# Rounding expert matrices memory to memory beside the attention

**Profile.** One profiled execution on the slowest core, in us unless ns is written; L12 is line 12 of the kernel. 1 busy time (PEld: TensorE's weight loads), 2 busy tenths in 40 slices (PEclk: granted clock), 3 DMA queues, 4 the chain that ended last, 5 costly groups with the idle time before them and its releaser, 6 DMA issues.

```text
span 1125.6 us, 20995 instructions; the slowest of 8 cores (1101.5 to 1125.6 us)
## 1 busy us (share of the span) xinstructions
PE 975.4 (87%) x6352; PEld 524.4 (47%) x6471; DVE 503.8 (45%) x1186; ACT 529.3 (47%) x877; POOL 317.1 (28%) x423
## 2 busy tenths in 40 slices
PE   3988979899989999979912799999999999999990
PEld 1455545556555655545501344444444444444440
DVE  3566656567656767676757222020202020202353
ACT  2566656666766677668855312212121312131352
POOL 1123334444543442212100243030312121231144
PEclk9999999999998999999955799999999999999995
DMA  9986977986896676326876989999898989893893
GB/s 247 166 160 149 159 160 152 189 175 154 151 187 163 162 166 152 113 104 200 279 263 241 237 216 195 228 193 227 173 233 160 236 158 248 151 298 98 293 359 148
DMA packets 48602, 217.92 MB, mean 194 GB/s; under 512 B 6141, under 2 KB 6141, under 8 KB 39152
## 3 DMA queue, kind: packets, MB, share of 16 engines
q0 software_dynamic: 23728, 101.43, 50.7%
q1 hardware_dynamic: 24768, 115.15, 29.6%
HBM read 219.50 MB, written 67.11 MB: 255 GB/s over the span
## 4 chain that ended last, share of the span: by engine, by line
PE 68%; DMA 13%; issue 6%; DVE 5%; POOL 3%; ACT 3%; DVEq 0%; SPq 0%; POOLq 0%; ACTq 0%; another core or an unknown queue 0%
PE ps L1426 19%; PE ps L1402 19%; PE ps L518 9%; DMA w<-AR 6%; DMA AR<-w 5%; PE ps L563 4%; PE ps L1028 3%; PE ps L595 2%; PE ps L798 2%; PE ps L788 1%; PE ps L1338 1%; DVE AR L1234 1%; DMA AR<-hsT 1%; PE ps L892 1%; PE ps L939 1%
## 5 line engine op out<-in xcount | busy, mean ns | idle before, releaser
L1402 PE MATMUL ps<-AR 128*128 128x512 bf16 x1000 | 226.8, 382 | 2.8 <-ACT AR L1505 1.7
L1426 PE MATMUL ps<-AR 128*128 128x512 bf16 x969 | 217.6, 379 | 3.0 <-ACT AR L1541 1.8
L518 PE MATMUL ps<-AR 128*128 128x512 bf16 x753 | 180.0, 381 | 1.3 <-issue 0.4
L1541 ACT ACTIVATE AR<-ps 128x512 bf16<-128x512 f32 x128 | 76.1, 597 | 164.6 <-PE ps L1402 154.3
L1426 PEld LDWEIGHTS ps<-AR 128*128 128x128 bf16 x992 | 95.4, 98 | 111.6 <-issue 2.2
L1402 PEld LDWEIGHTS ps<-AR 128*128 128x128 bf16 x1024 | 93.8, 98 | 111.7 <-issue 5.0
L1505 ACT ACTIVATE AR<-ps 128x1024 bf16<-128x1024 bf16 x32 | 32.8, 1024 | 171.4 <-PE ps L1338 171.4
L518 PEld LDWEIGHTS ps<-AR 128*128 128x128 bf16 x768 | 71.8, 98 | 73.0 <-issue 3.1
L1462 DVE TENSOR_SCALAR AR<-ps,gcol 128x512 f32<-128x512 f32 x48 | 33.8, 746 | 147.4 <-PE ps L1426 147.4
L1584 POOL DMA_INDIRECT accd<-AR,idxc x24 | 38.1, 1586 | 155.3 <-DVE AR L1462 104.4
L552 DVE CAST AR<-ps 128x512 bf16<-128x512 f32 x96 | 65.8, 685 | 30.3 <-PE ps L518 30.1
(11 more groups left out here) (184 smaller groups left out, 1512.6 us busy)
## 6 DMA issues: line engine op xcount, KB each, us to landing
AR<-w POOLq DMA_DIRECT2D x56, 512.0 KB, 7.4
w<-AR SPq DMA_DIRECT2D x56, 512.0 KB, 4.3
AR<-w POOLq DMA_DIRECT2D x28, 1024.0 KB, 20.4
AR<-w SPq DMA_DIRECT2D x28, 1024.0 KB
AR<-w SPq DMA_DIRECT2D x8, 2048.0 KB, 15.6
AR<-hs SPq DMA_DIRECT2D x16, 512.0 KB, 5.9
accd<-AR SPq DMA_DIRECT2D x16, 512.0 KB, 3.2
AR<-accd SPq DMA_DIRECT2D x16, 512.0 KB, 9.3
```

The costliest lines, as they stand in the source:

```text
L518: mm = T.matmul(ps[:, 0:512], w[:, kk, 128 * (i % 2):128 * (i % 2 + 1)], g.hs_fm[b][:, 512 * kk:512 * (kk + 1)], start=(kk == 0), stop=(kk ...
L1402: mm = T.matmul(ps[:, 0:512], w1[:, kk, 128 * (m % 4):128 * (m % 4 + 1)], xe[:, KTOP * kk:KTOP * (kk + 1)], start=(kk == 0), stop=(kk == 7))
L1426: mm = T.matmul(pss[nh][:, 0:512], g.h_fm[kk][:, 128 * tm:128 * (tm + 1)], w2[:, kk % 4, 512 * nh:512 * (nh + 1)], start=(kk == 0), stop=( ...
L1541: A.activation(out=g.h_fm[m], in_=g.PS[(24 * e + m) % 6][:, 0:512], func=AF.Silu).then_inc(g.a_f1.sem, g.a_f1.up(e, m))
```

**Old kernel.**

| What | Value |
|---|---|
| time, median of 3 (lowest, highest) | 1122.25 us (1121.57, 1123.71) |
| the profiled execution: time, span of the slowest core (6) | 1127.13 us, 1125.6 us |
| spans of cores 0 to 7 | 1120.6, 1101.5, 1115.9, 1109.2, 1123.6, 1103.8, 1125.6, 1106.2 us |
| TensorE busy | 975.4 us (87%) |
| DMA share, core 6: 100 to 400 us, 450 to 500 us, 560 to 600 us, 620 to 640 us | 0.78 to 0.80, 0.22 to 0.28, 0.80, 0.97 |
| software queue q0 | 101.43 MB, 50.7% of the 16 engines' span |
| hardware queue q1 | 115.15 MB, 29.6% |
| ScalarE's six casts of expert 0 (L1520), core 6 | start 581.4 to 611.4 us, 3.6 us each |
| expert 0 and expert 1 begin on core 6 | 628.88 us, 692.39 us; the next ones follow every 57.87 us |
| starts of L669 (row scales) in units 1 to 15, core 6 | 71.5, 103.3, 130.8, 165.2, 192.6, 223.6, 250.9, 277.8, 304.5, 336.1, 365.2, 392.0, 419.0, 445.3, 471.9 us |
| the same in units 1 to 12, core 1 | 71.6, 102.7, 130.4, 160.5, 188.2, 216.2, 242.6, 269.4, 296.1, 323.7, 350.3, 377.1 us |

**Task.**

```
x = layernorm(x + attention(x))      # 4 heads of 256, delta rule in chunks of 32, conv + silu on q, k, v
probs = softmax(x @ choice_w.T)      # 8 experts
G, I = top_k(probs over the tokens, 512 of 2048 per expert)
h = silu(x[I] @ w1[e])               # w1: 8 x 1024 x 2048 float32
y = G * (h @ w2[e])                  # w2: 8 x 2048 x 1024 float32
x = layernorm(x + scatter_add(y))
```

**Modification.** Each chunk of 2048 columns is rounded by one DMA from DRAM to DRAM, issued by GpSimd, with no bounce tile and no wait. There are 72 chunks in place of 56: the first matrix of expert 0 (into a new DRAM tensor `w116`) and the second matrices of all eight experts; 4 or 5 are issued per unit over all 16 units. SyncE's stores are gone. When TensorE is through with the last unit's value products, SyncE loads the first expert's rounded w1 and three quarters of its rounded w2, 1 MB each, behind the first four residual tiles; the staging places and the casts of ScalarE and GpSimd are gone. GpSimd issues w1 pieces 4 and 5 ahead of the first gather.

```diff
@@ -18,7 +18,7 @@
 
 S, D, H, DK = 2048, 1024, 4, 256
 NCH, NT, E, KTOP, FF = 16, 16, 8, 512, 2048
-NPC = 56
+NPC = 72
 ADDED = 6
 PLAIN = 8
 EPS_L2, EPS_RMS, EPS_LN = 1e-6, 1e-5, 1e-5
@@ -116,6 +116,7 @@
     dram("x1s", [S, D], "Internal", BF16)
     dram("accd", [S, D], "Internal")
     dram("w216", [E, 4, 128, 4096], "Internal", BF16)
+    dram("w116", [1, 4, 128, 4096], "Internal", BF16)
 
     ii, jj = np.mgrid[0:128, 0:128]
     rtab = np.zeros((128, 16, 8, 4), dtype=ml_dtypes.bfloat16)
@@ -173,7 +174,7 @@
     g.d["wt"] = cols(ar.alloc("wt", 12288, U), 2048, 6)
     g.d["dg"] = cols(ar.alloc("dg", 6144, U), 3072, 2)
     g.d["pre"] = ar.alloc("pre", 6 * 516, U)
-    g.d["bnc"] = [ar.alloc(f"bnc{i}", 2048, U) for i in range(2)]
+    ar.alloc("spare", 4096, U)
     g.d["ofm"] = ar.alloc("ofm", 16384, UP)
     late = g.ofm[:, 12288:16384]
     g.d["st_hs"], g.d["st_wk"] = g.ofm[:, 0:8192].bitcast(F32), g.ofm[:, 8192:12288].bitcast(F32)
@@ -212,7 +213,6 @@
     own = ar.alloc("fin", 8 * D, M4, F32)
     lent = [g.d[n][i].bitcast(F32)[:, D * j:D * (j + 1)] for n in ("w1r", "w2r") for i in (2, 3) for j in range(2)]
     g.d["fin"] = cols(own, D, 8) + lent
-    g.d["ste"] = [own[:, 0:4 * D], own[:, 4 * D:8 * D], ysc]
 
     for n, shp, dt in (
         ("small_s", [128, 99], F32), ("gt4", [128, 192], F32), ("go4", [128, 192], F32),
@@ -1138,9 +1138,15 @@
 
 
     Y.wait_ge(g.pe_V.sem, g.pe_V.at(NU - 1, 1))
-    for i in range(2):
-        Y.wait_ge(g.d_bs[i].sem, g.d_bs[i].at(NPC - 2 + i))
-    for t in range(6):
+    for t in range(4):
+        sp_res(g, Y, t)
+    Y.wait_ge(g.d_cv[0].sem, g.d_cv[0].at(15))
+    for Q in range(4):
+        d = g.d_e0[Q]
+        Y.dma_start(out=g.w1r[Q], in_=g.w116[0][Q]).then_inc(d.sem, d.up(Q))
+    for Q in range(3):
+        load_w2(g, Y, Q)
+    for t in range(4, 6):
         if t == 4:
             Y.wait_ge(g.pe_o.sem, g.pe_o.at(NU - 3, 3))
             Y.wait_ge(g.pe_ss.sem, g.pe_ss.at(NU - 1))
@@ -1394,7 +1400,7 @@
                 T.wait_ge(g.a_gx.sem, g.a_gx.at(e, 3))
             Q = 4 * e + m // 4
             if m % 4 == 0 and e == 0:
-                T.wait_ge(g.a_e0.sem, g.a_e0.at(Q))
+                T.wait_ge(g.d_e0[Q].sem, g.d_e0[Q].at(Q))
             elif m % 4 == 0:
                 T.wait_ge(g.d_w1[Q % 6].sem, g.d_w1[Q % 6].at(Q))
             w1 = g.w1r[Q % 6].rearrange("p (kk q) -> p kk q", kk=8)
@@ -1416,10 +1422,7 @@
                 Q = 4 * e + kk // 4
                 if tm == 0:
                     T.wait_ge(g.a_f1.sem, g.a_f1.at(e, kk))
-                    if kk % 4 == 0 and e == 0:
-                        s = g.a_e0 if Q < 2 else g.p_e0
-                        T.wait_ge(s.sem, s.at(4 + Q))
-                    elif kk % 4 == 0:
+                    if kk % 4 == 0:
                         T.wait_ge(g.d_w2[Q % 6].sem, g.d_w2[Q % 6].at(Q))
                 w2 = g.w2r[Q % 6].rearrange("p (kk q) -> p kk q", kk=4)
                 for nh in range(2):
@@ -1507,30 +1510,10 @@
                  func=AF.Copy).then_inc(g.a_gx.sem, g.a_gx.up(e, c))
 
 
-def first_place(g, x):
-
-    return g.w1r[x] if x < 4 else g.w2r[x - 4]
-
-
-def act_first(g, A, x):
-
-    if x == 0:
-        A.wait_ge(g.pe_V.sem, g.pe_V.at(NU - 1, 1))
-    A.wait_ge(g.d_e0[stage(x)].sem, g.d_e0[stage(x)].at(x))
-    A.activation(out=first_place(g, x), in_=g.ste[stage(x)], func=AF.Copy).then_inc(g.a_e0.sem, g.a_e0.up(x))
-
-
-def pool_first(g, P, x):
-    P.wait_ge(g.d_e0[stage(x)].sem, g.d_e0[stage(x)].at(x))
-    P.tensor_copy(out=first_place(g, x), in_=g.ste[stage(x)]).then_inc(g.p_e0.sem, g.p_e0.up(x))
-
-
 def act_moe(g, A):
     A.wait_ge(g.v_r2.sem, g.v_r2.at("sub"))
     A.activation(out=g.probs[:, :], in_=g.probs[:, :], func=AF.Exp).then_inc(g.a_exp.sem, g.a_exp.up())
     A.activation(out=g.orm[:, 1:2], in_=g.c_eps[:, 3:4], func=AF.Silu)
-    for x in range(6):
-        act_first(g, A, x)
     for i in range(4):
         act_gx(g, A, 0, i)
     for e in range(E):
@@ -1564,11 +1547,9 @@
         P.wait_ge(g.d_x1b[i].sem, g.d_x1b[i].at(NT - 4 + i))
     for t in range(NT - 6, NT):
         P.wait_ge(g.d_x1f[t % 6].sem, g.d_x1f[t % 6].at(t))
-    pool_gather(g, P, 0)
     load_w1(g, P, 4)
     load_w1(g, P, 5)
-    for x in (6, 7):
-        pool_first(g, P, x)
+    pool_gather(g, P, 0)
     pool_gather(g, P, 1)
     for e in range(E - 1):
         for Q in range(4 * e + 6, 4 * e + 10):
@@ -1622,34 +1603,14 @@
     Y.dma_start(out=g.w2r[Q % 6], in_=g.w216[e][q]).then_inc(d.sem, d.up(Q))
 
 
-def stage(x):
-
-    return x % 3
-
-
-def sp_stage(g, Y, x):
-
-    if x >= 3:
-        Y.wait_ge(g.a_e0.sem, g.a_e0.at(x - 3))
-    d = g.d_e0[stage(x)]
-    Y.dma_start(out=g.ste[stage(x)], in_=g.w1[0][x] if x < 4 else g.w2[0][x - 4]).then_inc(d.sem, d.up(x))
-
-
 def sp_moe(g, Y):
-    for i in range(2):
-        Y.wait_ge(g.d_bs[i].sem, g.d_bs[i].at(NPC - 2 + i))
+    Y.wait_ge(g.d_cv[1].sem, g.d_cv[1].at(NPC - 1))
     Y.wait_ge(g.v_lg.sem, g.v_lg.at(NT - 1))
     for i in range(4):
         Y.wait_ge(g.d_x1b[i].sem, g.d_x1b[i].at(NT - 4 + i))
     for t in range(NT - 6, NT):
         Y.wait_ge(g.d_x1f[t % 6].sem, g.d_x1f[t % 6].at(t))
-    for x in range(6):
-        sp_stage(g, Y, x)
-    for c in range(4):
-        Y.wait_ge(g.d_ga[c].sem, g.d_ga[c].at(0))
-    for x in (6, 7):
-        sp_stage(g, Y, x)
-    for Q in range(4, 4 * E):
+    for Q in range(3, 4 * E):
         load_w2(g, Y, Q)
 
 
@@ -1899,16 +1860,15 @@
                 ).then_inc(g.d_hs[b].sem, g.d_hs[b].up())
 
 
-def chunk_of(w, x):
-
-    j = x % 8
-    return w[1 + x // 8][j // 2][:, 2048 * (j % 2):2048 * (j % 2 + 1)]
+def chunk_of(w1, w2, x):
+
+    w, (e, j) = (w1, (0, x)) if x < 8 else (w2, divmod(x - 8, 8))
+    return w[e][j // 2][:, 2048 * (j % 2):2048 * (j % 2 + 1)]
 
 
 def pool_cast(g, P, x):
-    if x >= 2:
-        P.wait_ge(g.d_bs[x % 2].sem, g.d_bs[x % 2].at(x - 2))
-    P.dma_start(out=g.bnc[x % 2], in_=chunk_of(g.w2, x)).then_inc(g.d_bl[x % 2].sem, g.d_bl[x % 2].up(x))
+    d = g.d_cv[0 if x < 16 else 1]
+    P.dma_start(out=chunk_of(g.w116, g.w216, x), in_=chunk_of(g.w1, g.w2, x)).then_inc(d.sem, d.up(x))
 
 
 def pool_wo(g, P):
@@ -1940,8 +1900,10 @@
                 pool_scale_wo(g, P, x[1] - 5)
         elif x[0] == "t":
             n, k = x[1:]
-            if k % 2 == 1 and 4 * n < NPC:
-                pool_cast(g, P, 4 * n + k // 2)
+            if k % 2 == 1:
+                pool_cast(g, P, 9 * n // 2 + k // 2 + (n % 2 == 1 and 1))
+            if k == 8 and n % 2 == 0:
+                pool_cast(g, P, 9 * n // 2 + 4)
             if k in (2, 6):
                 for h, begin in enumerate((0, 3, 7), 1):
                     if begin <= n < begin + 3:
@@ -1972,9 +1934,6 @@
     Y.dma_start(out=g.c1_s[:, :], in_=g.c1_dram[:, :]).then_inc(g.d_c1.sem, g.d_c1.up())
     sp_first(g, Y)
     Y.dma_start(out=g.c2_s[:, :], in_=g.c2_dram[:, :]).then_inc(g.d_c2.sem, g.d_c2.up())
-    for x in range(NPC):
-        Y.wait_ge(g.d_bl[x % 2].sem, g.d_bl[x % 2].at(x))
-        Y.dma_start(out=chunk_of(g.w216, x), in_=g.bnc[x % 2]).then_inc(g.d_bs[x % 2].sem, g.d_bs[x % 2].up(x))
     sp_out(g, Y)
     sp_moe(g, Y)
     sp_final(g, Y)
```

More of the change, by code:

```diff
@@ L85 @@
     ("a_x1b", 1), ("a_x1f", 1), ("pe_xp", 1), ("a_xf", 1), ("pe_lg", 1), ("v_lg", 1), ("a_exp", 1), ("v_r2", 1),
-    ("pe_r", 1), ("v_oh", 1), ("pe_ls", 1), ("v_ix", 1), ("v_rr", 1), ("a_e0", 1), ("p_e0", 1),
+    ("pe_r", 1), ("v_oh", 1), ("pe_ls", 1), ("v_ix", 1), ("v_rr", 1),
     ("pe_gx", 1), ("a_gx", 1), ("pe_f1", 1), ("a_f1", 1), ("pe_f2", 1), ("v_f2", 1), ("a_fin", 1),
 ]
-SLOTS = [("d_hs", 4), ("d_w", 6), ("d_bl", 2), ("d_bs", 2), ("d_res", 6), ("d_x1b", 4), ("d_x1f", 6), ("d_w1", 6),
-         ("d_ga", 4), ("d_w2", 6), ("d_e0", 3), ("d_sc", 4), ("d_fl", 8)]
+SLOTS = [("d_hs", 4), ("d_w", 6), ("d_res", 6), ("d_x1b", 4), ("d_x1f", 6), ("d_w1", 6),
+         ("d_ga", 4), ("d_w2", 6), ("d_e0", 4), ("d_sc", 4), ("d_fl", 8), ("d_cv", 2)]
 HEADS = ["x_dg"]
```

**After the run.** The kernel needs nearly the same time, 0.48% more.

The changed kernel took 1128.8 us (median), the one before 1123.3 us in the same set of runs: ratio 1.0048 with an interval of 1.0024 to 1.0071, so slower by about half a per cent. The forecast was 1100 us. Medians in this document are those of all runs of a kernel; the ratios leave out runs in which the cores of one die showed a lower granted clock (one of the changed kernel's six, 1191.5 us), and without such runs no median here moves by more than 0.8 us.

The account below looks back on a forecast made before the run. Up to the routing, TensorE's chain of units with GpSimd in it was taken as the bound; 1122 minus 19 (GpSimd's waits) minus 3 (expert 0's staging) gave about 1100 us, between 1090 and 1114.

Parts of the forecast that it names:

- GpSimd's wait held the units back: Units: GpSimd's waits for bounce stores, 99.5 us in all, delay row scales; removing them takes 18 to 20 us off the slowest core.
- the seven 1 MB loads at 467 us meet a share of 0.2 to 0.3: Behind the units: expert 0's early weight loads find the DMA engines only 0.2 to 0.3 busy; no cost was counted.
- One pass replaces two on the DMA engines, so 4.5 chunks per unit should drain: Units: with one pass per chunk, even 4.5 chunks per unit should drain at the old DMA share of 0.8.
- The forecast's worst case: Units: slower memory-to-memory rounding, over 6 us per chunk, makes heads 3 and 4's weights late; about 1140 us, slower given 0.09.
- its slower outcome: Whole kernel: the change makes it slower by over 0.2%; chance 0.09.
- The first expert's staging and casts: Behind the routing: eight 2 MB stagings and ScalarE's casts go; the stagings slowed the gather, so 2 to 3 us are won.
- a quicker gather: Behind the routing: without stagings filling the engines, the gather's 4.85 us landing and TensorE's 6.4 us wait shrink; 2 to 3 us.
- ScalarE's six casts: Behind the routing: ScalarE's casts were done at 615 us, ahead of the first expert product, so not on the path.

**Why the prediction was wrong.**

**The main cause.** The roundings gained what the forecast had for them, up to 20 us on the slowest core, and the stretch behind the units, to which the forecast gave no cost, took 27 us more than before. In the changed kernel GpSimd issues the last of the 72 roundings at 483 us, when the token tiles have begun and SyncE has started 7 MB of loads for the first expert. The 16 DMA engines are full (share 0.95 to 1.02 from 450 to 520 us). Residual tile 0, 512 KB that VectorE adds to the output product, needs 14.8 us to land, tile 4 needs 50.3 us, and VectorE, and behind it TensorE, stands 12.1 and 16.2 us. With the same loads in the same place and only the chunks brought forward, five per unit so that the last is issued at 429 us, the kernel took 1102.4 us and the one stand left was 2.4 us on the slowest core. That is 26.4 us less than the changed kernel's 1128.8, and it names the cause: roundings that outlast the units. The early loads make it worse where the roundings run late, and cost next to nothing where these are over.

**GpSimd's wait held the units back: right, and nearly with its size.** The forecast took 18 to 20 us from the units. On core 6 the scales of unit 15 start 20.2 us earlier (471.9 to 451.7), on core 1 only 4.4 us. With the second matrices rounded memory to memory and all else as before, the kernel took 1106.2 us, 16 to 17 us less than the 1122 to 1124 us of the kernel before. What lay behind it was told too simply. With the old wait on the chunk before last put back into that kernel it took 1111.4 us. So the missing wait is worth 2 to 5 us, and one transfer in place of two, with the same wait, 11 to 13 us: a chunk then landed in 8.4 us where a load took 7.4 and a store 4.3, and GpSimd waited 25.2 us in all in place of 99.5.

**The step that failed: "the seven 1 MB loads at 467 us meet a share of 0.2 to 0.3".** That share was read from the kernel before, whose 56 chunks end in unit 13, so that at 450 us the DMA engines lay idle. It is also a mean: in steps of ten microseconds the share between 450 and 500 us ran from 0.00 to 0.66 there. The change itself fills this stretch: four or five chunks per unit over all sixteen units put the last nine into units 14 and 15, and with units that end 20 us earlier the loads are issued from 448 us on and not at 467. The number was right and belonged to a schedule that the change takes away; what the loads met was a share of 1.01. In the sum the cost of this meeting stood at nothing, and it measured 26.4 us. These are ten microseconds of the kernel before (core 6), with the DMA share and the GB/s as the last two columns:

```profile
450.00:460.00 10.00, 9.95 (x77) 5.88 (x77) 7.94 (x13) 6.53 (x15) 0.00 (x0) 1.00 0.00 0
```

With the loads moved behind the token tiles and the chunks left as they were, the kernel took 1111.9 us and one stand of 9.4 to 11.8 us remained. So even without early loads the late roundings cost about 10 us (1111.9 against 1102.4), and with them 26. Putting a few tiles first is no cure: with residual tiles 4 and 5 issued ahead of the 7 MB the kernel took 1126.8 us; the store of tile 0 then took 42.8 us, and tile 6 waited for its place. That store stood behind the loads in SyncE's own queue too, so this run alone does not say whether the queue or the engines held it; with the roundings over and the same 7 MB ahead, a store took at most 22.9 us on the two cores looked at. Late loads with early roundings, both cures at once, were not run.

The Trainium skill says in DMA: Bandwidth & Descriptors, section Issuing engines are not separate DMA queues, that transfers started by SyncE, ScalarE or GpSimd run on the same 16 DMA engines and interleave. The trace agrees: with GpSimd's roundings in flight and none of the first expert's loads issued yet, residual tile 0 on SyncE's queue landed in 14.5 us, and in 5.1 us when the roundings were over.

**"One pass replaces two on the DMA engines, so 4.5 chunks per unit should drain": they drained, but the engines were hardly relieved.** With 56 chunks and no wait the share between 200 and 300 us was 0.71 to 0.73 at about 15 chunks (four per 26.7 us). An estimate from that, with the few weight loads of the stretch counted in, is 4.8 us of all the engines for one chunk; the bounce had 0.75 to 0.80 at a slightly slower pace. With at most two in flight the share was 0.58 for the same traffic (88 and 89 GB/s), which is 3.9 us: more roundings in flight raise the share that each takes, so the share is no plain measure of the room that is left. At 4.5 per unit it was 0.92, at five 1.01, and even five held pace with the units and made no weights late. The forecast's worst case (weights of later heads late) did not come; its slower outcome came by another way, which the forecast did not name.

**The first expert's staging and casts: right in size, with a part overlooked.** The forecast took 2 to 3 us for a quicker gather. The kernel with the chunks brought forward and the one with the old staging and casts differ by 1106.2 - 1102.4 = 3.8 us, with no long stand in either. From the routing's start to the end the changed kernel needed 547.3 us in the mean of its cores, the one with the old staging 551.7. On core 6 the gather landed in 4.30 us in place of 4.85, and from the start of expert 0's products to that of expert 1's it took 59.0 us in place of 63.5. About 4 of this can be seen in the kernel before: TensorE stood 2.48 us from 646.1 us on, and its next eight matmuls took 3.42 us in place of 1.89, at a granted clock of 0.55 from 648.5 to 652.3 us. The changed kernel has neither. GpSimd's and VectorE's timelines of the kernel before, core 6 (start, us, line, operation):

```profile
644.55 3.60 POOL L1525 CAST AR<-AR 128x4096 bf16<-128x4096 f32 x1 [21.28 <-DMA AR<-w]
```

```profile
644.82 3.35 DVE L1324 TENSOR_TENSOR gcol<-lsb 128x4 f32<-128x4 f32 x1
...
663.45 0.17 DVE L1324 TENSOR_TENSOR gcol<-lsb 128x4 f32<-128x4 f32 x1
```

This addition of four columns takes 0.17 us, and took 3.35 us while GpSimd's cast of the first expert ran; both ended within 0.1 us of each other, and TensorE waited for VectorE's list behind it. The forecast looked at ScalarE's six casts, which were off the path, and passed over GpSimd's two.

**Why slower and not level.** The time is that of the slowest core. Before, the cores lay between 1101.5 and 1125.6 us, as GpSimd's waits cost each of them another amount: the change took 4 to 20 us from their units, most from the slowest. The new stands of 24 to 29 us hit every core alike, and all ended between 1119.0 and 1126.5 us in the profiled run. Core 6, the slowest before, won 20.2 us in the units and 6.9 us behind them and lost 27.0 us between, so it came out level (1125.6 and 1125.5 us), and so did core 0; the other six, most of which had less to win, ended 1.4 to 24.9 us later. The profiled run of before, 1127.1 us, lay above the timed ones (1121.6 to 1125.0), so the medians differ by more than the two profiles. The rest of the 5.5 us between the medians was not taken apart further.

**What was left of the forecast.** But for the tail of the roundings its sum held: with the chunks brought forward, and nothing else altered in the change, the kernel took 1102.4 us, against the 1100 us forecast.

**What to carry to other kernels.**

Background transfers with no wait in them have no brake either: ask when the last one lands, and what the first urgent transfer behind it meets, before reading idle DMA time off the old trace. A share of busy time is a property of the old schedule; where a change moves work into the stretch, that work has to be added first, and the sum checked against what an urgent transfer can bear. If the tail of a background stream collides, bringing the stream forward (26 us here) can do more than ordering the urgent queue (2 us here, for two tiles put first).

**What the runs showed of the hardware that was not expected.**

- A rounding transfer from memory to memory of 512 KB (1 MB read) held the 16 DMA engines for 3.9 us with two in flight, and 4.8 us with no limit set, both estimates from the share (0.58 and 0.71 for about 15 in 100 us). At a share of 1.01 the engines moved about 115 GB/s in a stretch of roundings, counted by what they write, and 316 GB/s in a stretch of mostly plain loads.
- An issue on SyncE can take long, and a full share alone does not make it so: at a share of 1.01 with roundings in flight the issues of the seven 1 MB loads took 7.4 to 12.2 us together (one of them 6.2 us), and the store of a token tile at 490.7 us kept SyncE 6.85 us; at 1.02 with the roundings over, the same seven took 3.5 to 4.6 us.
- A VectorE addition of four columns stood for the whole of a GpSimd cast (3.35 us in place of 0.17). The Trainium skill describes this in SBUF — State Buffer, section SBUF: two separate sides: a VectorE operation with two inputs in SBUF and a GpSimd operation that reads SBUF exclude each other on a shared pair of ports for the whole instruction. The traces agree: on three cores of the kernel before and seven of the one with memory to memory alone the addition started while a cast of 3.6 us ran, took 1.32 to 3.35 us, and ended within 0.1 us of the cast each time. No run here varied the operands.
